# Softmax weights also in PSUM, and three small jobs of VectorE on GpSimd, in the edge stage of a graph attention kernel

## The edit

ScalarE writes the softmax weights of a pair a second time, into a spare piece of a PSUM bank (`weight_ps`), ahead of the two writes into SBUF. VectorE multiplies seven of a chunk's eight value rows by the weights from PSUM. GpSimd multiplies the last value row by the weights from SBUF, when it comes to the pair that will reuse the buffer, and after the last pair for the chunks left. GpSimd also computes `nfc` and `negrel` for the pair whose gathers it is about to issue. TensorE's `node_sums` waits for `exp_done` and `last_pv` as well.

```diff
--- before.py
+++ after.py
@@ -283,6 +283,7 @@
             return ps[:, b * 512:(b + n) * 512]
 
         EF_BANK, EP_BANK, Q_BANK, MAX_BANK, SEG_BANK = 0, 1, 2, 6, 7
+        weight_ps = bank(MAX_BANK)[:, 2 * P + 4 * H:2 * P + 4 * H + XC].rearrange("p (u j h) -> p u j h", u=2, j=CH)
 
         const_ld = sem("const_ld")
         edge_ld = sem("edge_ld")
@@ -323,7 +324,9 @@
         k_added = sem("k_added")
         q_ps = sem("q_ps")
         q_used = sem("q_used")
+        nfc_rdy = sem("nfc_rdy")
         rel_rdy = sem("rel_rdy")
+        last_pv = sem("last_pv")
         cut_rdy = sem("cut_rdy")
         ct_ps = sem("ct_ps")
         cut2_rdy = sem("cut2_rdy")
@@ -332,6 +335,7 @@
         chunk_max = sem("chunk_max")
         bt_ps = sem("bt_ps")
         sub_done = sem("sub_done")
+        exp_ps = sem("exp_ps")
         exp_done = sem("exp_done")
         pv_done = sem("pv_done")
         far_done = sem("far_done")
@@ -720,12 +724,31 @@
 
             with pool.Else():
 
-                def slot(k, r, i):
-                    if not runs(k):
-                        return
+                def weigh_last_values(k, u, r):
+                    rows = kv[2 * r + u]
+                    values = rows[:, CH - 1, 0:D].rearrange("p (h d) -> p h d", h=H)
+                    wait(pool, exp_done, 2 * k + u + 1)
+                    pool.nop(nofuse=True)
+                    nc.gpsimd.tensor_tensor(values, values, rows[:, CH - 1, D:ACC].unsqueeze(2).to_broadcast([P, H, DH]), ALU.mult).then_inc(last_pv, 1)
+
+                def prepare_pair(k, r, i):
                     pool.wait_ge(epk_ld[r], 32 * (i + 1))
                     pool.nop(nofuse=True)
+                    wait(pool, hot_e_rdy, 2 * (k - RING) + 2)
+                    pool.nop(nofuse=True)
+                    nc.gpsimd.tensor_copy(nfc[:, r, :], windows_all[:, bass.ds(4 * k, 4)]).then_inc(nfc_rdy, 1)
+                    pool.wait_ge(nfc_rdy, k + 1)
+                    pool.nop(nofuse=True)
+                    nc.gpsimd.tensor_tensor(negrel[:, r, :, :], nfc[:, r, 0:2].unsqueeze(2).to_broadcast([P, 2, CH]), epk[:, r, :, :, 1], ALU.subtract).then_inc(rel_rdy, 1)
+
+                def slot(k, r, i):
+                    if runs(k):
+                        prepare_pair(k, r, i)
                     for u in range(2):
+                        if not (isinstance(k, int) and k < RING):
+                            weigh_last_values(k - RING, u, r)
+                        if not runs(k):
+                            continue
                         wait(pool, seg_ps, 2 * (k - RING) + u + 1)
                         pool.nop(nofuse=True)
                         for j in range(CH):
@@ -733,6 +756,9 @@
                                                     bass.IndirectOffsetOnAxis(ap=epk[:, r, u, j, 0:1].bitcast(i32), axis=0)).then_inc(kv_in[2 * r + u], 16)
 
                 pair_slots(pool, slot)
+                for k in range(PAIRS - RING + 1, PAIRS):
+                    for u in range(2):
+                        weigh_last_values(k, u, k % RING)
 
             power = 2 * (GROUPS + 1)
 
@@ -871,6 +897,8 @@
 
                 def exps(k, r):
                     act.wait_ge(sub_done, k + 1)
+                    nc.scalar.activation(weight_ps[:, :, :, :].rearrange("p u j h -> p u h j"),
+                                         S[:, r, :].rearrange("p (u h j) -> p u h j", u=2, h=H), ACT.Exp, scale=SCALE).then_inc(exp_ps, 1)
                     for u in range(2):
                         nc.scalar.activation(kv[2 * r + u][:, :, D:ACC].rearrange("p j h -> p h j"),
                                              S[:, r, u * CH * H:(u + 1) * CH * H].rearrange("p (h j) -> p h j", h=H), ACT.Exp, scale=SCALE).then_inc(exp_done, 1)
@@ -1087,7 +1115,9 @@
 
                 def node_sums(k, u, r):
                     c = 2 * k + u
+                    pe.wait_ge(exp_done, c + 1)
                     pe.wait_ge(pv_done, c + 1)
+                    pe.wait_ge(last_pv, c + 1)
                     pe.wait_ge(hot_e_rdy, c + 1)
                     wait(pe, osb_rdy, c)
                     for j in range(CH):
@@ -1490,27 +1520,16 @@
                     nc.vector.tensor_tensor(S[:, r, :], S[:, r, :], Mm[:, :], ALU.subtract).then_inc(sub_done, 1)
 
                 def weigh_values(k, u, r):
-                    rows = kv[2 * r + u]
-                    values = rows[:, :, 0:D].rearrange("p j (h d) -> p j h d", h=H)
-                    dve.wait_ge(exp_done, 2 * k + u + 1)
-                    nc.vector.tensor_tensor(values, values, rows[:, :, D:ACC].unsqueeze(3).to_broadcast([P, CH, H, DH]), ALU.mult).then_inc(pv_done, 1)
-
-                def prepare_pair(k, r, i):
-                    dve.wait_ge(epk_ld[r], 32 * (i + 1))
-                    pairs.step(nc.vector.tensor_copy(nfc[:, r, :], windows_all[:, bass.ds(4 * k, 4)]))
-                    pairs.wait()
-                    nc.vector.tensor_tensor(negrel[:, r, :, :], nfc[:, r, 0:2].unsqueeze(2).to_broadcast([P, 2, CH]), epk[:, r, :, :, 1], ALU.subtract).then_inc(rel_rdy, 1)
-
-                prepare_pair(0, 0, 0)
+                    values = kv[2 * r + u][:, 0:CH - 1, 0:D].rearrange("p j (h d) -> p j h d", h=H)
+                    dve.wait_ge(exp_ps, k + 1)
+                    nc.vector.tensor_tensor(values, values, weight_ps[:, u, 0:CH - 1, :].unsqueeze(3).to_broadcast([P, CH - 1, H, DH]), ALU.mult).then_inc(pv_done, 1)
 
                 def slot(k, r, i):
-                    before, after = (r - 1) % RING, (r + 1) % RING
+                    before = (r - 1) % RING
                     if runs(k):
                         add_edge_keys(k, 0, r, i)
                     if runs(k - 1):
                         chunk_maxima(k - 1)
-                    if runs(k + 1):
-                        prepare_pair(k + 1, after, i + (r + 1) // RING)
                     if runs(k):
                         multiply(k, 0, r)
                     if runs(k - 1):
@@ -1529,7 +1548,7 @@
                         weigh(r)
                         group_maxima(k, r)
 
-                turn_steps = 8 * RING
+                turn_steps = 7 * RING
                 for k in range(RING):
                     slot(k, k, 0)
                 with dve.Fori(1, PAIRS // RING - 1) as i:
```

## The computation

```python
scores = jnp.einsum('ehd,ehd->eh', q[dst], k[src] + ep[:, None, :]) * scale
scores = scores * ew[:, None]
m = jax.ops.segment_max(scores, dst, num_segments=n)
ex = jnp.exp(scores - m[dst])
s = jax.ops.segment_sum(ex, dst, num_segments=n)
attn = ex / s[dst]
out = jax.ops.segment_sum(attn[:, :, None] * v[src], dst, num_segments=n)
```

## The kernel as it stood

| | before |
|---|---|
| time, median of 3 | 2489.35 us (2486.43 to 2491.79) |
| profiled execution: time / span | 2490.43 / 2488.7 us |
| TensorE matmul busy | 2064.0 us (83%) |
| VectorE busy | 1755.3 us (71%) |
| ScalarE busy | 1110.5 us (45%) |
| GpSimd busy | 1318.4 us (53%) |
| granted TensorE clock, mean | 0.932 of full speed |

### Profiler output for the unedited kernel

One profiled execution on the slowest core, in us unless ns is written; L12 is line 12 of the kernel. 1 busy time (PEld: TensorE's weight loads), 2 busy tenths in 40 slices (PEclk: granted clock), 3 DMA queues, 4 the chain that ended last, 5 costly groups with the idle time before them and its releaser, 6 DMA issues.

```text
span 2488.7 us, 35603 instructions
## 1 busy us (share of the span) xinstructions
PE 2064.0 (83%) x9433; PEld 1653.1 (66%) x9433; DVE 1755.3 (71%) x3142; ACT 1110.5 (45%) x2065; POOL 1318.4 (53%) x1126
## 2 busy tenths in 40 slices
PE   4886788888888888888888839999999839999994
PEld 2555677666666666666766626666666638888884
DVE  5774889999899898998989924655665544444442
ACT  0002767767667676676676612222222203333331
POOL 1114777777787777777777600222222324444443
PEclk8997989999999999999899969999999959999997
DMA  5666888887887888888888651222222134444445
GB/s 188 209 199 217 256 248 248 250 248 241 250 246 243 247 244 248 248 243 248 242 248 250 190 190 35 81 83 76 86 84 68 45 98 68 70 75 71 73 73 137
DMA packets 243603, 427.18 MB, mean 172 GB/s; under 512 B 45167, under 2 KB 151560, under 8 KB 243129
## 3 DMA queue, kind: packets, MB, share of 16 engines
q0 software_dynamic: 86496, 241.66, 34.4%
q1 hardware_dynamic: 148696, 169.81, 22.2%
q10 hardware_dynamic: 8321, 14.63, 1.7%
HBM read 346.04 MB, written 86.34 MB: 174 GB/s over the span
## 4 chain that ended last, share of the span: by engine, by line
PE 40%; POOL 24%; issue 19%; DVE 9%; DMA 3%; ACT 2%; ACTq 1%; SPq 0%; POOLq 0%; DVEq 0%
POOL arena L732 23%; PE ps L1194 8%; PE ps L1204 8%; PE ps L1166 7%; PE ps L1141 7%; PE ps L1094 3%; DMA arena<-kv_rows,epk 3%; PE ps L1151 2%; DVE arena L1496 2%; DVE S L1460 2%; DVE arena L1456 2%; ACT hots L923 2%; PE ps L961 1%; PE ps L1062 1%; PE ps L1159 1%
## 5 line engine op out<-in xcount | busy, mean ns | idle before, releaser
L732 POOL DMA_INDIRECT arena<-kv_rows,epk x816 | 953.0, 1168 | 266.9 <-issue 244.1
L1094 PE MATMUL ps<-arena,hots 128*128 128x264 f32 x1632 | 433.2, 424 | 116.2 <-DVE arena L1496 115.1
L1094 PEld LDWEIGHTS ps<-arena,hots 128*128 128x128 f32 x1632 | 334.8, 210 | 190.4 <-DVE arena L1496 127.3
L1062 PE MATMUL ps<-q_win,hots 128*128 128x256 f32 x1632 | 404.7, 404 | 0.6 <-DVE arena L1456 0.3
L1062 PEld LDWEIGHTS ps<-q_win,hots 128*128 128x128 f32 x1632 | 320.8, 202 | 55.7 <-issue 4.3
L692 POOL TENSOR_TENSOR rs<-ve,half 128x3 f32<-128x3 f32 (+2 forms) x60 | 54.1, 901 | 534.3 <-DVE ve L1569 365.4
L768 POOL DMA_INDIRECT sum_rows<-arena,to_node x112 | 192.5, 1719 | 253.7 <-DVE arena L1754 197.9
L1447 DVE TENSOR_TENSOR arena<-arena,ps 128x2048 f32<-128x2048 f32 x102 | 232.9, 2284 | 81.7 <-DMA arena<-kv_rows,epk 81.7
L866 ACT ACTIVATE far_e<-iota,negrel 128x128 bf16<-128x128 f32 x816 | 248.6, 387 | 0.0
L1456 DVE TENSOR_TENSOR arena<-arena,ps 128x1024 f32<-128x1024 f32 x204 | 239.7, 1216 | 0.3 <-PE ps L1062 0.2
L1460 DVE TENSOR_REDUCE S<-arena 128x64 f32<-128x2048 f32 x102 | 233.0, 2284 | 1.8
(11 more groups left out here) (211 smaller groups left out, 2727.6 us busy)
## 6 DMA issues: line engine op xcount, KB each, us to landing
efb<-in_edge_attr SPq DMA_DIRECT2D x102, 256.0 KB, 4.2
dst_row<-dst SPq DMA_DIRECT2D x102, 256.0 KB, 4.1
arena<-xs_rows SPq DMA_DIRECT2D x56, 260.0 KB, 3.3
acc_rows<-osb SPq DMA_DIRECT2D x102, 132.0 KB, 3.5
arena<-kv_rows,epk POOLq DMA_INDIRECT x816, 4.0
q_win<-q_rows SPq DMA_DIRECT2D x102, 128.0 KB, 2.5
kv_rows<-early SPq DMA_DIRECT2D x49, 256.0 KB, 2.2
arena<-in_L_ffn_W ACTq DMA_DIRECT2D x16, 512.0 KB, 10.4
```

Of the source, the lines that this page charges most:

```text
L732: pool.indirect_dma_start(kv[2 * r + u][:, j, :], None, kv_rows[:, :], bass.IndirectOffsetOnAxis(ap=epk[:, r, u, j, 0:1].bitcast(i32), axi ...
L1062: last = nc.tensor.matmul(bank(Q_BANK + 2 * n, 2)[:, j * D:(j + 1) * D], hot_n[u][:, n * (CH // 2) + j, :], q_win[:, u, :], start=True, st ...
L1094: last = nc.tensor.matmul(bank(SEG_BANK)[:, 0:ACC], hot_e[u][:, j, :], kv[2 * r + u][:, j, 0:ACC], start=j == 0, stop=j == CH - 1)
```

## On the chip

New time over old: 1.3076, so slower.

The changed kernel takes 3254.88 us (median of 4, 3252.35 to 3257.83) against 2489.52 us before: 1.3076 times as long, 95% interval 1.3053 to 1.3098, or 765 us more. The direction was as predicted, and so was the main mechanism, GpSimd's wait for the node sums; the time lies above the predicted range of 2780 to 3070 us, and a second wait, for edge data, stands in no term of the prediction.

The account below looks back on a forecast made before the run. GpSimd was taken to bound: 20.0 us of gathers, 4.6 to 6.4 us per half and 0.8 us give 30.1 to 33.6 us; at 33, 48 pairs times 9.1 us, less about 10 us, gave 2915 us (2780 to 3070).

Parts of the forecast that it names:

- what limits the stage: Gather stage: GpSimd is the limit, its row gathers and the gaps before them taking 23.9 us per pair of chunks.
- the saving: GpSimd's gathers: with weights in PSUM none is stretched, so 16 with gaps take 20.0 us, 3.8 us less per pair.
- the small instructions: The two node number instructions put on GpSimd: 0.8 us more in a pair.
- the wait at the node sums: GpSimd, before each half's gathers: sums of 3.73 to 5.52 us; with multiplication and handing over, 4.6 to 6.4 us more.
- handing over: Between GpSimd and TensorE around the node sums: 0.3 us in each half of a pair.
- TensorE starting late: TensorE, held at the node sums, starts the next queries late and may add 2 to 3 us.
- The strongest way to the other side: Sums do not hold GpSimd; pair about 22 us, VectorE binds, near 2390 us; faster by over 0.2% given 0.04.

## Review

### Why the prediction was right in direction and too low in size

**The main cause.** GpSimd multiplies the last value row of a chunk and, as its next step, waits until TensorE has summed that same chunk. It spent 665.2 us in this wait, where the kernel before had no such wait worth naming (2.7 us). With the same instructions and the multiplications moved one pair earlier, among the gathers, the kernel took 2429.03 us instead of 3254.88; with only the last row put on GpSimd in the order of the change, and nothing else of it, it took 3203.93 us. So the order alone makes 713 of the 765 us (one timed run), and with all of the work but another order there is no loss.

**Right: what limits the stage.** The prediction read GpSimd's gathers as the limit, 23.9 us for a pair of chunks. With the weights read from PSUM, the node numbers on GpSimd and nothing multiplied there, the kernel falls from 2490.63 to 2433.66 us and the gathers from a mean of 1168 ns to 960. A pair becomes only 1.5 us shorter (22.2 us, from 23.7), though its 16 gathers take 3.3 us less: VectorE is then busy for 570.63 of 600 us, so it has become the limit. How much of the gain is due to the shorter gathers and how much to the two instructions fewer on VectorE is not shown.

**Right: the saving.** It put the 16 gathers of a pair with their gaps at 20.0 us, once none is stretched; in the changed kernel they are (777.1 + 230.3) / 51 = 19.75 us, without the gaps of the 96 gathers that wait for node sums. It also estimated the multiplication at 0.6 us (measured 0.62) and the small instructions at 0.8 us, where (11.4 + 7.5 + 8.3 + 1.3) us over 51 pairs are about 0.6.

**Mis-sized: the wait at the node sums.** GpSimd waits once for each of the two chunks of a pair. The prediction gave each wait 0.3 us for handing over and 3.73 to 5.52 us for the sums, 4.0 to 5.8 us, and took a pair near the upper end. Measured: 665.2 us over 96 waits, 6.9 us each, 13.9 us in a pair. Two things make it longer. The sums are slow: a chunk's sums take 5.85 us in the mean (596.2 / 102), where they took 4.25 us (433.2 / 102) before, and each of the 96 that GpSimd waits for takes 5.2 to 6.9 us. TensorE stands idle for 6.2 to 11.3 us ahead of them (16.1 us ahead of the first). Its granted clock from 700 to 1300 us is 0.77 of full speed where it was 0.93, and it is 0.61 to 0.69 in the three sums looked at, between the two levels of 1.2 and 2.4 GHz. And the handing over is about 1.0 us, not 0.3: 0.2 us from the end of the multiplication to the first matmul and 0.8 us from the last matmul to the next gather (ends of matmuls are modelled in the profile). The warm 3.73 us did not belong in the range, since the prediction itself has TensorE wait for the multiplication before each of these sums.

**Missing: the wait for edge data.** The sum has no term for it, that is, it put it at nothing. GpSimd's first instruction of a pair now waits 4.0 us for SyncE's load of that pair's edge data. Over the launch this wait is 204.2 us, 17.6 of them in the first pair, where it was 20.0 us before, 18.5 of them in the first pair. The load stands in SyncE's turn behind a node row that waits for a 0/1 matrix of ScalarE, and ScalarE and VectorE do their part for it only after TensorE is let go. When this load was put first in SyncE's turn, the kernel took 3171.47 us, 83 us less; it did not gain the whole wait, since another wait, for a 0/1 matrix of ScalarE, stands close behind. The prediction allowed 2 to 3 us for TensorE starting late, but the 33 us that it took lie within the 30.1 to 33.6 us that it had summed without them.

**The sum again.** Gathers, two multiplications, two waits at the node sums, the small instructions and the edge data: 19.75 + 1.24 + 13.9 + 0.6 + 4.0 = 39.5 us for a pair instead of 33; the trace has 39.4 us. The 6.5 us that are missing, times 48 pairs, are 312 us, and with the predicted 2915 us that is 3227 us. Of the 28 us that remain to 3254.88, most lie behind the last gather: it ends 742 us later than before, the whole span 762 us later. From the last gather to the end of the last node sums it is 48.3 us, where it was 31.7 us.

**The strongest way to the other side** was that the wait would be hidden, near 2390 us. GpSimd does its instructions in order and had nothing else to do; the wait was in full view. The size named for that case is 39 us below what the kernel takes once the order is mended (2429.03 us), with a pair at 22.4 us where the prediction named 22.

### What to carry to other kernels

When work is handed to an engine that also runs ahead as a producer, look at the next wait in that engine's program: if it waits for a consumer of the work just done, the whole consumer is on the producer's path, in each turn. Do such work as soon as its input is there, and let a stretch of independent work stand between it and the wait. When a loop begins to ping-pong, size every step of it by its slow form. Here these were the sums after idle time at a lower clock, both handovers, and a load that started only when the loop came round.

### What the runs showed of the hardware

GpSimd's elementwise multiplication can be held up like its gathers. With the weights in SBUF and the last row on GpSimd, a gather that started 0.06 us after VectorE's multiplication of two SBUF operands (L1512) took 2.77 us, and GpSimd's own multiplication 1.73 us instead of 0.62 (the mean of all 102 is 815 ns, against 622 with the weights in PSUM). GpSimd and VectorE of that kernel:

```profile
1115.07 2.77 POOL L743 DMA_INDIRECT arena<-kv_rows,epk  x1 [0.30 <-issue]
...
1119.90 1.73 POOL L729 TENSOR_TENSOR arena<-arena 128x256 f32<-128x256 f32 x1 [0.81 <-DMA epk<-epack]
```

```profile
1115.01 2.01 DVE L1512 TENSOR_TENSOR arena<-arena 128x1792 f32<-128x1792 f32 x1
...
1119.14 2.01 DVE L1512 TENSOR_TENSOR arena<-arena 128x1792 f32<-128x1792 f32 x1
```

The second ends at 1121.15, and GpSimd's multiplication at 1121.63. By the Trainium skill, SBUF — State Buffer, section "Who interferes with whom", "A DVE instruction with two SBUF inputs contends with a GpSimd instruction that reads SBUF"; by that rule, the trace agrees in the row of GpSimd's own multiplication. That a gather is held up too is what its own row shows.

The same idle time ahead of the node sums does not always cost the same: in the kernel with the rows weighed one pair earlier, two sums after 2.37 us of idle took 5.49 and 3.80 us, at a granted clock of 0.69 and 1.00 of full speed. In the 16.6 us between them the clock was 1.00; why the first fell below it and the second did not is not shown.

```profile
1000.63 5.49 PE L1123 MATMUL ps<-arena,hots 128*128 128x264 f32 x16 [2.37 <-DVE arena L1524]
...
1022.87 3.80 PE L1123 MATMUL ps<-arena,hots 128*128 128x264 f32 x16 [2.37 <-DVE arena L1524]
```
